# First expert layer with the weights stationary, copied within SBUF into a ring of four buffers

**Profiler page.** The page is one execution under the profiler, slowest core; times in us unless marked ns, Lnnn a source line. Parts: engine busy times, 40 slices in busy tenths (PEclk is TensorE's granted clock), DMA queues, the critical chain, the costliest instruction groups (busy, mean ns, idle before and its releaser), DMA issues.

```text
span 182.6 us, 3731 instructions
## 1 busy us (share of the span) xinstructions
PE 161.5 (88%) x986; PEld 129.3 (71%) x990; DVE 112.8 (62%) x411; ACT 91.9 (50%) x226; POOL 96.6 (53%) x114
## 2 busy tenths in 40 slices
PE   0899998888895879899999999999999999999950
PEld 0678897775552375347668989889898898898840
DVE  1468899987697997487755455554555555544410
ACT  2237988664685540144445555555555544555410
POOL 0354477754432003774766667667676676442342
PEclk9999999999999985999999999999999999999996
DMA  5999999923202300120121121111111121100000
GB/s 160 271 320 374 299 270 413 382 106 122 103 16 99 140 5 13 46 59 15 44 46 45 39 61 44 49 38 50 51 47 44 32 62 44 47 18 31 29 30 17
DMA packets 7319, 18.63 MB, mean 102 GB/s; under 512 B 2069, under 2 KB 2464, under 8 KB 6657
## 3 DMA queue, kind: packets, MB, share of 16 engines
q1 hardware_dynamic: 5122, 13.97, 22.6%
q0 software_dynamic: 2176, 4.40, 8.9%
HBM read 14.10 MB, written 4.39 MB: 101 GB/s over the span
## 4 chain that ended last, share of the span: by engine, by line
PE 69%; DVE 14%; ACT 7%; issue 5%; DMA 2%; POOL 2%; SPq 0%; DVEq 0%; ACTq 0%; POOLq 0%
PE banks L985 17%; PE banks L976 8%; PE banks L968 7%; PE banks L958 7%; PE banks L965 7%; PE banks L964 7%; ACT prob L432 5%; PE banks L875 3%; DVE bn L552 3%; PE banks L920 3%; PE banks L937 2%; PE banks L841 2%; PE banks L830 2%; DMA cst<-in_const 2%; PE banks L822 2%
## 5 line engine op out<-in xcount | busy, mean ns | idle before, releaser
L368 POOL DMA_INDIRECT out_rows<-rows,scatter_at x34 | 35.1, 1031 | 29.3 <-DVE rows L801 17.2
L361 POOL DMA_INDIRECT rows<-x_rows,gather_at x34 | 33.8, 994 | 25.2 <-DVE gather_at L756 15.1
L985 PE MATMUL banks<-w2s,ut 128*128 x272 | 36.1, 276 | 1.3 <-DVE rows L801 1.3
L797 DVE TENSOR_TENSOR u<-banks,sa 128x512 f32<-128x512 f32 x34 | 23.5, 691 | 20.4 <-PE banks L968 18.9
L985 PEld LDWEIGHTS banks<-w2s,ut 128*128 128x128 f32 x272 | 33.0, 192 | 1.7 <-issue 1.7
L486 ACT ACTIVATE ut<-banks 128x512 f32<-128x512 f32 x34 | 20.3, 597 | 19.4 <-PE banks L976 19.4
L480 ACT ACTIVATE sa<-banks 128x512 f32<-128x512 f32 x34 | 20.3, 597 | 15.4 <-PE banks L968 11.7
L801 DVE SCALAR_TENSOR_TENSOR rows<-banks,rows 128x128 f32<-128x128 f32 x34 | 11.9, 351 | 23.8 <-PE banks L985 23.8
L964 PE MATMUL banks<-w1hi,hthi 128*128 x54 | 23.4, 433 | 0.0
L976 PEld LDWEIGHTS banks<-cst,u 128*128 128x128 f32 x136 | 16.9, 140 | 6.9 <-issue 3.2
L968 PE MATMUL banks<-w1hi,htlo 128*128 x54 | 21.3, 394 | 0.0
(11 more groups left out here) (106 smaller groups left out, 257.6 us busy)
## 6 DMA issues: line engine op xcount, KB each, us to landing
wraw<-in_w SPq DMA_DIRECT2D x4, 1024.0 KB, 17.2
x_rows<-x SPq DMA_DIRECT2D x8, 264.0 KB, 2.3
xs<-in_x SPq DMA_DIRECT2D x8, 256.0 KB, 6.7
w2s<-in_w SPq DMA_DIRECT2D x1, 2048.0 KB, 22.5
ctxt<-in_ctx_t SPq DMA_DIRECT2D x4, 308.0 KB, 6.1
ctxk<-in_ctx_k SPq DMA_DIRECT2D x4, 308.0 KB
rows<-x_rows,gather_at POOLq DMA_INDIRECT x34, 2.6
out_rows<-rows,scatter_at POOLq DMA_INDIRECT x34, 2.3
```

What stands on the lines that cost most here:

```text
L361: pool.indirect_dma_start(rows[:, i, :], None, x1_rows, bass.IndirectOffsetOnAxis(gather_at[:, i:i + 1], 0)).then_inc(g_rows[i % NQ], 16)
L368: pool.indirect_dma_start(out, bass.IndirectOffsetOnAxis(scatter_at[:, i:i + 1], 0), rows[:, i, 0:D], None, bounds_check=TOKENS - 1, oob_i ...
L797: dve.tensor_tensor(u[:, odd, :], ps_g3[odd][:, :], sa[:, odd, :], ALU.mult).then_inc(v_u, 1)
L985: last = pe.matmul(ps_y[:, 0:D], ut[:, k % 2, c * P:(c + 1) * P], w2s[:, bass.ds(e * (FC * D) + c * D, D)], start=(c == 0), stop=(c == FC ...
```

**Starting point.**

| | before |
|---|---|
| median of three runs | 184.95 us (184.74 to 186.74) |
| the profiled execution, its own time | 185.07 us |
| its span in the profile | 182.6 us |
| TensorE busy, whole span | 161.5 us (88%) |
| TensorE busy, 97 to 160 us | every microsecond of it, at a granted clock of 1.00 |
| weight loads / VectorE / ScalarE / GpSimd busy | 129.3 / 112.8 / 91.9 / 96.6 us |
| chain that ended last, share of TensorE | 69% |
| DMA while inputs and weights load (slices 4 and 8 of 40) | 374 and 413 GB/s, engines 90% busy or more |
| DMA in the tile loop (140 to 160 us) | 46 GB/s, engines 17% busy |

**Reference program.**

```python
x = x + xattn(ctx, ctx, layernorm(x), mask)          # one head, masked softmax, merge weights
h = layernorm(x).reshape(-1, 128)
route = softmax(h @ router_w + router_b)
max_prob, max_ind = route.max(1, keepdims=True), argmax(route, 1)
for e in range(8):
    a, g = split(h @ w1[e], 2, axis=1)               # 128 -> 512 and 512
    y = silu(a) * g @ w2[e]                          # 512 -> 128
    out = where(max_ind == e, y, out)
x = x + out * max_prob
```

**Change tried.** The first layer's result is made already turned: 128x128 blocks of the expert's weights are stationary and the turned input moves, so that the product needs no transpose (`turn_product`, `ut` and their waits go), and the tile pipeline has one stage less. It is plain float32 for all tiles; the high and low parts go, with `w_hi`, `w_lo` and `low_part`. The first weights of all experts stay in SBUF (`w1s`); for each tile SyncE copies the 128 x 1024 float32 of its expert within SBUF to one of four buffers (`wexp`), from where TensorE reads at fixed addresses. A copy waits for the first layer of four tiles before. The tile's expert numbers are computed ahead of the gather addresses, and the sums of the second layer have two banks.

```diff
-        w1hi = sb("w1hi", [P, E * 2 * F], F32R)
-        w1lo = sb("w1lo", [P, E * 2 * F], F32R)
+        w1s = sb("w1s", [P, E * 2 * F])
+        wexp = sb("wexp", [P, NW, 2 * F])                       # NW = 4
...
-        ps_a, ps_g3, ps_ut, ps_ht, ps_y = bank[0:2], bank[2:4], bank[4:6], bank[6], bank[7]
+        ps_a, ps_g3, ps_y, ps_ht = bank[0:2], bank[2:4], bank[4:6], bank[6:8]
...
+            def load_expert(t):
+                if t >= NW:
+                    sp.wait_ge(p_gg, t - NW + 1)
+                e = sp.value_load(tile_expert[0:1, t:t + 1], min_val=0, max_val=E - 1)
+                sp.dma_start(wexp[:, t % NW, :], w1s[:, bass.ds(e * (2 * F), 2 * F)]).then_inc(l_w1[t % NW], 16)
...
-            load_w1(1)
-            load_w1(2)
-            load_w1(3)
+            for q in range(4):
+                cols = slice(q * E * F // 2, (q + 1) * E * F // 2)
+                sp.dma_start(w1s[:, cols], w1[:, cols]).then_inc(l_w1s, 16)
...
+            used = load_tiles(sp)
+            sp.wait_ge(l_w1s, 64)
+            for t in range(TILES):
+                if t < TMIN:
+                    load_expert(t)
+                else:
+                    with sp.If(used > t):
+                        load_expert(t)
...
-            for i in range(LO_GAP):
-                w_lo(i)
-            dve.wait_ge(p_inv, 1)
-            then(dve.tensor_copy(inv0[:], ps_inv[:, 0:TPAD]))
-            then(dve.tensor_tensor(inv[:], ps_inv[:, TPAD:2 * TPAD], inv0[:], ALU.add))
-            dve.tensor_scalar(gather_at[:], inv[:], 1.0, 1.0, ALU.max, ALU.subtract).then_inc(v_gat, 1)
             wide = [P, TPAD, E]
...
             dve.tensor_copy(tiles_used[:], tend[:, E - 1:E]).then_inc(v_te, 1)
+            dve.wait_ge(p_inv, 1)
+            then(dve.tensor_copy(inv0[:], ps_inv[:, 0:TPAD]))
+            then(dve.tensor_tensor(inv[:], ps_inv[:, TPAD:2 * TPAD], inv0[:], ALU.add))
+            dve.tensor_scalar(gather_at[:], inv[:], 1.0, 1.0, ALU.max, ALU.subtract).then_inc(v_gat, 1)
...
             def first_layer(k):
                 odd = k % 2
-                e = expert(k)
-                pe.wait_ge(a_hthi, k + 1)
+                pe.wait_ge(l_w1[k % NW], 16 * (k // NW + 1))
+                pe.wait_ge(a_ht, k + 1)
                 if k >= 2:
                     pe.wait_ge(v_u, k - 1)
...
-                    pe.matmul(ps[:, :], hthi[:, odd, :], whi, start=True, stop=False)
-                    pe.matmul(ps[:, :], hthi[:, odd, :], wlo, start=False, stop=False)
-                    if c == 0:
-                        pe.wait_ge(v_htlo, k + 1 - PLAIN)
-                    pe.matmul(ps[:, :], htlo[:, odd, :], whi, start=False, stop=True).then_inc(done, 1)
+                for c in range(HC):                             # HC = 8
+                    ps = (ps_a if c < FC else ps_g3)[odd]
+                    last = pe.matmul(ps[:, c % FC * P:(c % FC + 1) * P], wexp[:, k % NW, c * P:(c + 1) * P], ht[:, odd, :],
+                                     start=True, stop=True)
+                    if c % FC == FC - 1:
+                        last.then_inc(p_a if c < FC else p_gg, 1)
...
-            def turn_product(k):
...
             def second_layer(k):
                 e = expert(k)
-                pe.wait_ge(a_ut, k + 1)
-                if k >= 1:
-                    pe.wait_ge(v_y, k)
+                pe.wait_ge(v_u, k + 1)
+                if k >= 2:
+                    pe.wait_ge(v_y, k - 1)
                 for c in range(FC):
-                    last = pe.matmul(ps_y[:, 0:D], ut[:, k % 2, c * P:(c + 1) * P],
+                    last = pe.matmul(ps_y[k % 2][:, 0:D], u[:, k % 2, c * P:(c + 1) * P],
                                      w2s[:, bass.ds(e * (FC * D) + c * D, D)], start=(c == 0), stop=(c == FC - 1))
...
-            for k in range(-1, TILES + 2):
+            for k in range(-1, TILES + 1):
...
                 where_used(k, first_layer)
-                where_used(k - 1, turn_product)
-                where_used(k - 2, second_layer)
+                if k == 0:
+                    where_used(k + 1, turn_input)
+                where_used(k - 1, second_layer)
```

More of the change, by code:

```diff
@@ L28 @@
 F32 = mybir.dt.float32
-F32R = mybir.dt.float32r
 BF16 = mybir.dt.bfloat16
@@ L50 @@
 FC = F // P
-WCH = 512
-NWP = E * 2 * F // WCH
-WQ = NWP // 4
+HC = 2 * FC
+NW = 4
 BCUTS = (0, 8, 18, 26, 30, B)
@@ L59 @@
 ROUND = 1.5 * 2.0 ** 23
-HI_FIRST = 9
-LO_GAP = 5
-PLAIN = 7
 FAR = 2 * TOKENS
@@ L101, in build @@
         cst = sb("cst", [P, C_ALL])
-        w1hi = sb("w1hi", [P, E * 2 * F], F32R)
-        w1lo = sb("w1lo", [P, E * 2 * F], F32R)
+        w1s = sb("w1s", [P, E * 2 * F])
+        wexp = sb("wexp", [P, NW, 2 * F])
         w2s = sb("w2s", [P, E * FC * D])
-        wraw = sb("wraw", [P, E * 2 * F])
         x1 = sb("x1", [P, B, ROW])
@@ L180, in build @@
         ht = sb("ht", [P, 2, P])
-        hthi = sb("hthi", [P, 2, P], F32R)
-        htlo = sb("htlo", [P, 2, P], F32R)
         sa = sb("sa", [P, 2, F])
         u = sb("u", [P, 2, F])
-        ut = sb("ut", [P, 2, F])
         banks = keep.enter_context(nc.psum_tensor("banks", [P, 8 * 512], F32))
@@ L202, in build @@
         l_ctxt = [sem(f"l_ctxt{i}") for i in range(NG // 2)]
-        l_w1 = [sem(f"l_w1{i}") for i in range(4)]
+        l_w1 = [sem(f"l_w1{i}") for i in range(NW)]
+        l_w1s = sem("l_w1s")
         s_rows = sem("s_rows")
@@ L207, in build @@
         p_rwc, p_router = sem("p_rwc"), sem("p_router")
-        a_xt, a_cc, a_exp, a_g, a_rexp, a_whi, a_num, a_xrw = (sem(n) for n in ("a_xt", "a_cc", "a_exp", "a_g", "a_rexp", "a_whi", "a_num", "a_xrw"))
+        a_xt, a_cc, a_exp, a_g, a_rexp, a_num, a_xrw = (sem(n) for n in ("a_xt", "a_cc", "a_exp", "a_g", "a_rexp", "a_num", "a_xrw"))
         v_bf, v_rwc, v_router, v_bn, v_mv, v_rs, v_fill, v_mask, v_max, v_nb, v_inv = (
@@ L217, in build @@
         v_chain = sem("v_chain")
-        v_wlo = sem("v_wlo")
         v_zero, v_pre, v_tok, v_sl1 = (sem(n) for n in ("v_zero", "v_pre", "v_tok", "v_sl1"))
@@ L223, in build @@
         g_out = sem("g_out")
-        p_ht, p_a, p_gg, p_ut, p_y = (sem(n) for n in ("p_ht", "p_a", "p_gg", "p_ut", "p_y"))
-        a_hthi, a_sa, a_ut = sem("a_hthi"), sem("a_sa"), sem("a_ut")
-        v_hg, v_htlo, v_u, v_y = sem("v_hg"), sem("v_htlo"), sem("v_u"), sem("v_y")
+        p_ht, p_a, p_gg, p_y = (sem(n) for n in ("p_ht", "p_a", "p_gg", "p_y"))
+        a_ht, a_sa = sem("a_ht"), sem("a_sa")
+        v_hg, v_u, v_y = sem("v_hg"), sem("v_u"), sem("v_y")
         def group(t, g):
@@ L233, in blocks @@
             return t[:, :, :].rearrange("k i (j d) -> k (i j) d", d=GW)
-        def wpiece(i):
-            return [w[:, i * WCH:(i + 1) * WCH] for w in (wraw, w1hi, w1lo)]
         def stage(g, part):
@@ L267, in _ @@
         def _(sp):
-            quarter = NWP * WCH // 4
             two = 2 * GB
@@ L280, in load_x @@
                 sp.dma_start(group(xs, g), x[:, GB * g:GB * g + GB, :]).then_inc(l_x[g], 16)
-            def load_w1(q):
-                sp.dma_start(wraw[:, q * quarter:(q + 1) * quarter], w1[:, q * quarter:(q + 1) * quarter]).then_inc(l_w1[q], 16)
+            def load_expert(t):
[3 more added lines that the diff above has]
+                sp.dma_start(wexp[:, t % NW, :], w1s[:, bass.ds(e * (2 * F), 2 * F)]).then_inc(l_w1[t % NW], 16)
             load_x(0)
@@ L303, in _ @@
             load_ctxt(2)
-            load_w1(0)
             load_x(5)
@@ L401, in _ @@
         def _(act):
[L402 to L405, removed]
             def copy_xt(g):
@@ L453, in _ @@
                     router_exponentials(k - 5, k - 4)
-            for i in range(HI_FIRST):
-                w_hi(i)
             router_exponentials(NG - 4, NG - 2)
             router_exponentials(NG - 1, NG - 1)
-            for i in range(HI_FIRST, NWP):
-                w_hi(i)
             act.wait_ge(v_a0, 1)
@@ L474, in step @@
                         act.wait_ge(p_gg, k)
-                    act.activation((ht if k + 1 < PLAIN else hthi)[:, q, :], ps_ht[:, 0:P], ACT.Copy).then_inc(a_hthi, 1)
+                    act.activation(ht[:, q, :], ps_ht[q][:, 0:P], ACT.Copy).then_inc(a_ht, 1)
                 if 0 <= k < end:
@@ L480, in step @@
                     act.activation(sa[:, odd, :], ps_a[odd][:, :], ACT.Silu).then_inc(a_sa, 1)
[L481 to L486, removed]
             for k in range(-1, TMIN - 1):
@@ L704, in then @@
                 dve.wait_ge(v_chain, steps[0])
[L706 to L709, removed]
             dve.memset(pre[:, 0, 0:1], 0.0).then_inc(v_zero, 1)
@@ L763, in _ @@
             dve.tensor_copy(tiles_used[:], tend[:, E - 1:E]).then_inc(v_te, 1)
+            dve.wait_ge(p_inv, 1)
+            then(dve.tensor_copy(inv0[:], ps_inv[:, 0:TPAD]))
+            then(dve.tensor_tensor(inv[:], ps_inv[:, TPAD:2 * TPAD], inv0[:], ALU.add))
+            dve.tensor_scalar(gather_at[:], inv[:], 1.0, 1.0, ALU.max, ALU.subtract).then_inc(v_gat, 1)
```

(27 more changed lines are left out.)

**Estimate beforehand.** The prediction took the kernel to be bound by TensorE from 75.4 us on, without a gap in the tile loop. Its sum was 185.0 - 3.7 (tiles) - 2.6 (shorter pipeline) + 1.3 (later start) = 180.0 us, range 177.5 to 184.0.

**Effect.** The edit saved 2.9% of the run time.

| | before | after |
|---|---|---|
| median | 185.58 us (four runs, 184.74 to 186.74) | 180.32 us (four runs, 179.51 to 181.16) |
| ratio | | 0.9713, 95% interval 0.9627 to 0.9799 |
| profiled execution, its time and span | 185.07, 182.6 us | 181.08, 178.9 us |
| tile loop: from the first input transpose to the end of the last sum | 101.99 us (75.36 to 177.35) | 97.14 us (77.11 to 174.25) |

The changed kernel is 5.3 us faster by the medians. In the profiles the tile loop is 4.85 us shorter.

The account below looks back on a forecast made before the run.

Parts of the forecast that it names:

- 2.78 us a tile and 3.7 us for all: TensorE in the tile loop: 0.38 us less on seven plain tiles, 0.04 on 27 split ones, 3.7 us together.
- The high and low parts on ScalarE and VectorE: Beside a busy TensorE in the tile loop: no longer making these parts of weights and input gives nothing directly.
- 2.6 us for the shorter pipeline: End of the tile loop: after the last first layer about 3.3 us remain instead of 5.9, 2.6 us less.
- 1.3 us for a later start: Start of the tile loop: the first four copies, 2 MB, meet the first gathers; 1.3 us allowed.
- The rival of slow copies: Tile loop: copies within SBUF at about 190 GB/s, a tile about 3.2 us, time about 193 us; slower given 0.12.

**Why the prediction was right, and which of its terms were wrong.**

The main cause of the gain is TensorE's own work in the tile loop, and it was predicted so: the tile loop runs on TensorE without a gap, and the change takes the four product transposes of each tile away (0.44 us). Measured from the chain of waits, a tile went from 3.16 us (first seven tiles, plain float32) and 2.83 us (the other 27, three float32r products of split operands) to 2.79 us for all. That is 7 x 0.37 and 27 x 0.04 us, unrounded 3.6 us of the 4.85 us by which the tile loop got shorter (101.99 to 97.14 us). The prediction had 2.78 us a tile and 3.7 us for all, so this step held.

**Most of it comes from the seven plain tiles.** With the kernel before run in plain float32 on all tiles, each took 3.16 us and the loop 110.89 us. So turning the layer saves 0.37 us a tile against the same arithmetic. The split form had already saved most of that in another way: its six products took 1.39 us, where the turned float32 layer takes 1.79 us, and that nearly eats up the 0.44 us of transposes.

**The high and low parts on ScalarE and VectorE.** That dropping them gives nothing by itself fits the profile: in 120 to 160 us TensorE is busy without a gap after the change as before it, while ScalarE has 12.6 us of work in these 40. No run took only these parts out.

**The step that failed: 2.6 us for the shorter pipeline.** The prediction took the stretch behind the last first layer, 5.9 us before and an estimated 3.3 after, and added the difference to the sum. But 3.55 us of the stretch before was TensorE work (the product transposes of the last two tiles and three second layers), which the price per tile already held; a second layer that leaves the end of the loop stands earlier in it. Only waits can be won there. Counted by the chains, the stretch shrank even more, from 5.78 to 2.62 us, but from the first input transpose to the last first layer the loop became only 1.70 us shorter, not 3.7. The waits in the whole loop, its length less the work of 34 tiles, went from 3.5 to 2.3 us: 1.2 us, in place of 2.6. With the longer pipeline put back in the changed kernel the loop grew by 0.65 us; with the second bank for the sums of the second layer taken away as well, by another 2.52 us, of which 0.9 us were a lower clock. So in the changed kernel that bank, which the prediction did not price, is worth more than the stage. How the 1.2 us won against the kernel before divide between the two is not shown: its end had product transposes between the second layers and kept the full clock, and the bank was not taken away from the shorter pipeline.

**The step that failed the other way: 1.3 us for a later start.** The prediction expected the first copies to meet the first gathers, and that is right: VectorE's first wait for a gather was 3.81 us with the copies and 2.75 us with the copies left out. But it cost at most 0.3 us. TensorE was held by its own run of matmuls without a consumer, which ended 5.2 us after the products for the gather addresses, 0.05 us after the first tile was ready; ScalarE got the first transposed input 0.44 us after their end, where it took 0.15 us without the copies. In two other profiles with the copies (a longer pipeline, with two banks and with one) these matmuls took 5.59 and 5.84 us, and the 0.15 us stayed. In the profile from the end of the products to the first input transpose it was 5.40 us before and 5.31 after.

**The two errors cancelled, and that was luck.** The loop was forecast to get 6.3 us shorter (3.7 of work, 2.6 of waits) and got 4.85 us shorter: 1.4 us too much, nearly all of it in the waits. The forecast loss of 1.3 us did not come, but for the 0.3 us that the loop's figure already holds. So the predicted 180.0 us met the measured 180.32, and the total was better than its parts.

**The rival of slow copies fell.** The prediction's strongest way to a slower kernel was copies within SBUF at half the rate of the loads, with 3.2 us a tile. A tile took 2.79 us. A copy of 512 KB landed 3.5 us after its issue (median; 4.4 at most), the loop moved 234 GB/s, and with the copies left out the tile loop was 96.89 us against 97.14. The Trainium skill, "DMA: Bandwidth & Descriptors", section "Where 436 GB/s comes from", says that copies from SBUF to SBUF are bound by the fabric and not by HBM, at 435 GB/s. The 234 GB/s here lie below that, and no run here drove copies alone to their limit.

**What stays open.** The stage ahead of the tile loop ended at 75.4 us in the profile before and at 77.0 us in the one after. The change does not fix it: the changed kernel without copies and the one with a longer pipeline have the same early code and started their loops at 75.1 and 75.3 us, while the one with a longer pipeline and a single bank started at 77.6. The two late profiles show a granted clock of 0.85 and 0.81 between 18 and 27 us, the four early ones 1.00 (the first row is from the profile after, the second from the one with a longer pipeline; the granted clock is the third number from the end):

```profile
18.00:27.00 9.00, 9.00 (x64) 8.53 (x63) 6.64 (x38) 7.94 (x26) 3.90 (x7) 0.85 1.04 357
```

```profile
18.00:27.00 9.00, 8.60 (x68) 7.97 (x67) 7.97 (x41) 8.42 (x31) 5.33 (x8) 1.00 1.03 368
```

In the profile after, the chain of waits of that stage holds 6.9 us for one piece of the input, `DMA xs<-in_x`, that landed at 14.9 us, and a TensorE that was busy 6.6 of the 9 us between 9 and 18 us, against 8.7 in an early one. The other late profile waits as long, but early ones wait for such a piece too: 5.2 us without the copies, and 6.3 us in the kernel before with all tiles plain. That a late input lowers the clock is only argued; it wasn't tried. The start explains the two profiled spans, which differ by 3.7 us: 4.85 us of the loop and 0.6 us behind the last sum (5.25 to 4.65), less a start that is 1.75 us later. The medians differ by 5.3 us. The changed kernel's four runs lie in two pairs, 179.5 to 179.6 and 181.1 to 181.2 us, as early and late starts would make them, but only one of them has a profile.

**What to carry to other kernels.**

When one engine runs without a gap, sum its work per unit over all units, and count separately only the waits in the fill and the drain; the length of a drain is no gain beside a price per unit that already holds its work. A turned layout that saves transposes must be priced against the arithmetic it replaces: against plain float32 it was worth 0.37 us a tile here, against split float32r products 0.04. A transfer that gets later costs only what it exceeds the slack of the engine that waits for it: 1.06 us later cost at most 0.3 us here.

**What the runs showed of the hardware.**

Waiting at the very end cost the clock as well. In the changed kernel with a longer pipeline and a single bank for the sums, TensorE stood idle for 1.33 us and 0.82 us between its last three second layers:

```profile
173.51 1.15 PE L921 MATMUL banks<-w2s,u 128*128 x8 [1.33 <-DVE rows L760]
175.48 2.07 PE L921 MATMUL banks<-w2s,u 128*128 x8 [0.82 <-DVE rows L760]
```

The last one, eight instructions, took 2.08 us in the chain instead of 1.17 us, at a granted clock of 0.52: the lower of its two levels, 1.2 GHz. Of the 2.52 us that the missing bank cost, 0.9 us were this lower clock. In the kernel before, with idle times of 0.20 and 1.10 us at the same place, the clock stayed at 1.00. The Trainium skill, "TensorE: Matmul & The Clock Gate", section "Part 1: The HAM clock gate", says that "the default state is throttled, and activity releases the throttle"; the run agrees in that the clock fell where TensorE had stood idle.
